# A fused macaron layer on eight cores: iota in two parts, a scaling moved to ScalarE, and new instruction orders

## What was changed

The iota of 1024 columns on GpSimd becomes one of 128 columns between the two halves of `power` and one of 896 behind them; the clearing of `mask_k` now follows the second iota. The transposes of the first two blocks become a step of their own, `T1a`. The scalings of job 4 (the first end FFN) move from VectorE to ScalarE, which needs minus mean times rstd from GpSimd. Job 4 uses PSUM banks 0 and 1 where it used 6 and 7, and the six `oproj` take the banks 6, 7, 4, 5, 6, 7. The lists of all five engines are new in order. VectorE takes both statistics of job 0 ahead of both scalings.

```diff
-WARM = [13, 2, 3, 4, 3, 3, 4, 3, 2, 2, 3, 2, 2]
+WARM = [13, 2, 3, 4, 3, 3, 4, 3, 2, 2, 3, 2]
+ALL_ACT_SCALED = [*ACT_SCALED, END_JOBS[0]]
...
     "pe": """
-        warm warm warm warm warm warm T1 warm K R T1 V K R V T1 G T1 warm T2 G Q K R Q V T2 Q K piece
-        piece Q piece piece R V Q row piece Q piece T2 piece scores scores piece M piece piece av row av
+        warm warm warm warm T1a warm warm T1 warm K R T1 V K R V T1 G T1 warm T2 G Q K R Q V T2 Q K
+        piece piece Q piece R piece V Q row piece Q piece T2 piece scores piece scores M piece piece av
...
-        scores av scores av av scores av early scores av back scores av av av av oproj oproj oproj
-        oproj warm T1 K warm warm V warm R T1 warm K R V
+        early av early scores av scores scores early early scores av back av av av oproj oproj oproj
+        oproj warm T1 warm K R warm V T1 warm K R V
...
     "act": """
-        wmix wmix xT relu xT tanh scale relu tanh scale xT G xT T2 G Q relu tanh Q T2 values Q relu Q
+        wmix xT wmix relu xT tanh scale relu tanh scale xT G xT T2 G Q relu tanh Q T2 values Q relu Q
...
-        exp exp exp exp z exp exp exp exp exp exp exp exp exp exp exp exp early exp exp z xT relu xT
-        tanh relu tanh
+        exp exp exp exp exp z exp exp exp exp exp exp exp exp exp exp exp exp early exp exp z scale xT
+        relu tanh xT relu tanh
...
     "dve": """
-        first whiten first whiten stats.a stats.a scale.a shift stats.a update stats.b shift update
-        masks scale.b valid stats.b mix low Q scale.b mix Q update low Q stats.b piece piece piece Q
+        first first whiten whiten stats.a stats.a scale.a shift stats.a update stats.b shift update
+        masks valid scale.b stats.b mix low Q scale.b mix Q update low Q stats.b piece piece piece Q
...
-        low_p oproj low_p low_p low_p low_p low_p low_p low_p edge low_p edge early low_p low_p stats.a
-        recip oproj recip oproj recip scale.a recip oproj oproj stats.a scale.a update update
+        divide low_p low_p oproj low_p low_p low_p edge low_p low_p edge low_p low_p early low_p stats.a
+        recip oproj recip oproj recip oproj recip oproj stats.a scale.a update update
...
     "pool": """
-        power power masks rstd.a rstd.a less rstd.a less rstd.b unit diff diff unit rstd.b values less
+        power masks power masks rstd.a rstd.a less rstd.a less rstd.b unit diff diff unit rstd.b values
...
-            banks = {0: (0, 1, 2, 3, 0), 1: (4, 5, 6, 7, 4), END_JOBS[1]: (2, 3, 6, 7, 0)}
+            banks = {0: (0, 1, 2, 3, 0), 1: (4, 5, 6, 7, 4), END_JOBS[0]: (0, 1, 0, 1, 0), END_JOBS[1]: (2, 3, 6, 7, 0)}
...
-            return (6, 7, 6, 7, 4, 5)[n]
+            return (6, 7, 4, 5, 6, 7)[n]
...
+                elif step == "T1a":
+
+                    bank = take(ffn_bank("T1", 0), s_xT, 1)
+                    pe.wait_ge(s_xn0, 1)
+                    for i in range(2):
+                        mm = pe.transpose(bank[:, i * TB:i * TB + TB], xn[:, 0, i, :], ident[:, :])
+                    mm.then_inc(s_t10, 1)
...
-                    act.wait_ge(s_nmr, ACT_SCALED.index(n) + 1)
+                    if n == END_JOBS[0]:
+                        act.wait_ge(s_end_nmr, 1)
+                    else:
+                        act.wait_ge(s_nmr, ACT_SCALED.index(n) + 1)
...
+                    if n == END_JOBS[0]:
+                        for rows, t in parts:
+                            mm = pool.tensor_scalar(nmr[0:rows, n, t], mv[0:rows, 0, n, t, 0], -1.0, None, ALU.mult)
+                        mm.then_inc(s_end_neg, 1)
                     for rows, t in parts:
                         mm = pool.tensor_tensor(rs[0:rows, k, n, t], ve[0:rows, k, n, t], minus_half[0:rows, t], ALU.pow)
                     mm.then_inc(s_rs[kind], 1)
+                    if n == END_JOBS[0]:
...
+                        for rows, t in parts:
+                            mm = pool.tensor_tensor(nmr[0:rows, n, t], nmr[0:rows, n, t], rs[0:rows, 0, n, t], ALU.mult)
+                        mm.then_inc(s_end_nmr, 1)
...
+                    part = (slice(0, TB), slice(TB, HR * TB))[n]
+                    pool.iota(count[:, part], pattern=[[1, part.stop - part.start]], base=part.start,
+                              channel_multiplier=0, allow_small_or_imprecise_dtypes=True).then_inc(s_count, 1)
+                    if n == 0:
+                        continue
                     pool.memset(mask_k[:, :], 0.0).then_inc(s_tmpp, 1)
-                    pool.iota(count[:, :], pattern=[[1, HR * TB]], base=0, channel_multiplier=0,
-                              allow_small_or_imprecise_dtypes=True).then_inc(s_count, 1)
```

More of the change, by code:

```diff
@@ L148 @@
     "pe": """
-        warm warm warm warm warm warm T1 warm K R T1 V K R V T1 G T1 warm T2 G Q K R Q V T2 Q K piece
-        piece Q piece piece R V Q row piece Q piece T2 piece scores scores piece M piece piece av row av
-        piece piece M piece piece scores scores T2 piece scores piece av piece Q piece Q row av piece
-        scores Q piece Q piece scores piece scores piece scores Q av piece Q av scores row scores scores
-        av piece piece av av piece piece scores piece av piece scores piece piece av scores av piece
@@ L154 @@
[L154 to L163, removed]
@@ L164 @@
-        scores av oproj av scores scores oproj av av scores scores av av early early scores scores early
-        scores av scores av av scores av early scores av back scores av av av av av oproj oproj oproj
-        oproj warm T1 K warm warm V warm R T1 warm K R V
+        warm warm warm warm T1a warm warm T1 warm K R T1 V K R V T1 G T1 warm T2 G Q K R Q V T2 Q K
+        piece piece Q piece R piece V Q row piece Q piece T2 piece scores piece scores M piece piece av
+        row av piece piece M scores piece piece scores T2 piece scores piece av piece Q piece scores row
@@ new lines @@
+        Q av piece piece Q scores piece av scores piece Q piece Q av scores piece scores Q scores row
+        scores av piece piece av av piece piece scores piece scores piece scores piece av piece av piece
+        scores piece av piece scores piece scores scores piece av av row av piece av scores piece piece
+        av scores piece av piece av piece scores scores piece av piece scores piece av scores piece av
+        piece scores scores scores piece av piece av scores row scores av piece av piece av piece av av
@@ new lines @@
+        piece av scores scores piece scores piece scores piece scores scores piece av av piece av piece
+        scores av piece scores piece scores piece scores piece scores av row av piece av av scores piece
+        av piece scores av piece scores piece av piece scores av piece scores piece scores av scores
+        scores piece av piece av scores piece av scores scores piece av scores piece av av piece piece
+        av scores av piece scores scores row av av scores av piece scores scores av av piece piece av
@@ L167 @@
+        scores av scores piece scores scores av piece scores av av piece av scores av scores scores av
+        scores row av av scores scores scores av av scores av scores av scores av av scores scores
+        scores av oproj scores av oproj av scores scores av av scores scores av scores av scores av av
+        early av early scores av scores scores early early scores av back av av av av oproj oproj oproj
+        oproj warm T1 warm K R warm V T1 warm K R V
     """,
     "act": """
-        wmix wmix xT relu xT tanh scale relu tanh scale xT G xT T2 G Q relu tanh Q T2 values Q relu Q
@@ L175 @@
-        tanh relu tanh
+        wmix xT wmix relu xT tanh scale relu tanh scale xT G xT T2 G Q relu tanh Q T2 values Q relu Q
+        tanh Q row values Q T2 exp exp M row z M exp T2 exp Q row exp Q Q exp exp Q exp Q exp z Q row
+        exp exp exp exp exp exp exp z values exp row exp exp exp exp values exp z exp exp exp exp exp
+        exp row exp exp exp exp exp z exp exp exp exp exp row exp exp exp exp exp exp z exp exp exp exp
+        exp exp exp exp exp exp row exp exp exp exp exp exp z exp exp exp exp exp exp row exp exp exp
@@ L176 @@
+        exp exp exp exp exp z exp exp exp exp exp exp exp exp exp exp exp exp early exp exp z scale xT
+        relu tanh xT relu tanh
     """,
     "dve": """
-        first whiten first whiten stats.a stats.a scale.a shift stats.a update stats.b shift update
-        masks scale.b valid stats.b mix low Q scale.b mix Q update low Q stats.b piece piece piece Q
-        piece scale.b neg update Q piece piece Q low edge piece edge piece neg piece piece stats.b piece
-        piece scale.b piece piece piece low piece edge neg piece piece Q Q piece piece edge piece Q
@@ L182 @@
[L182 to L191, removed]
@@ L192 @@
-        low_p low_p low_p edge low_p divide low_p low_p divide low_p low_p recip low_p oproj low_p recip
-        low_p oproj low_p low_p low_p low_p low_p low_p low_p edge low_p edge early low_p low_p stats.a
```

(66 more changed lines are left out.)

## The program it belongs to

```python
x = x + 0.5 * ffn(layernorm(x))
x = x + attn(layernorm(x))
x = x + 0.5 * ffn(layernorm(x))

# ffn, x of shape [1, 2048, 128], x_prev = x one token back (zero for the first)
xr, xk = mu_r * x + (1 - mu_r) * x_prev, mu_k * x + (1 - mu_k) * x_prev
out = sigmoid(xr @ W_r.T) * (square(relu(xk @ W_k.T)) @ W_v.T)

# attn, 16 heads of 64, causal
q, k, v = x @ w_q, x @ w_k, x @ w_v            # per head
y = softmax(mask(q @ k.T / 8)) @ v
return concat(y) @ w_o
```

## Where the time went without the edit

| | before |
|---|---|
| time, median of 3 runs | 190.52 us |
| profiled execution, its own time | 189.08 us |
| its span on the slowest core | 187.3 us |
| spans of the 8 cores | 186.5 to 187.3 us |
| TensorE matmul busy | 179.7 us (96%) |
| VectorE busy | 146.9 us (78%) |
| ScalarE busy | 120.1 us (64%) |
| GpSimd busy | 88.1 us (47%) |
| TensorE's share of the chain of waits | 84% |
| VectorE's share of the chain of waits | 8% |

### Profiler output for the unedited kernel

One profiled execution on the slowest core, in us unless ns is written; L12 is line 12 of the kernel. 1 busy time (PEld: TensorE's weight loads), 2 busy tenths in 40 slices (PEclk: granted clock), 3 DMA queues, 4 the chain that ended last, 5 costly groups with the idle time before them and its releaser, 6 DMA issues.

```text
span 187.3 us, 3865 instructions; the slowest of 8 cores (186.5 to 187.3 us)
## 1 busy us (share of the span) xinstructions
PE 179.7 (96%) x1043; PEld 147.9 (79%) x1045; DVE 146.9 (78%) x437; ACT 120.1 (64%) x295; POOL 88.1 (47%) x137
## 2 busy tenths in 40 slices
PE   7999799898999999999999999999999999999993
PEld 2567679696788888888787788889997878999952
DVE  1578969999899677989899898889995828633862
ACT  3348877456687857648856756586878768645332
POOL 4658561904358963446533333344545636434310
PEclk9999999999999999999999999999999999999999
DMA  5892000000000000000000000040401010000000
GB/s 75 165 358 115 5 0 0 7 0 0 0 5 1 0 11 0 0 0 3 3 0 0 0 3 6 18 100 7 61 15 49 1 14 17 0 5 0 2 3 28
DMA packets 3392, 5.08 MB, mean 27 GB/s; under 512 B 1150, under 2 KB 2220, under 8 KB 3116
## 3 DMA queue, kind: packets, MB, share of 16 engines
q1 hardware_dynamic: 3372, 4.83, 10.8%
HBM read 4.53 MB, written 0.14 MB: 25 GB/s over the span
## 4 chain that ended last, share of the span: by engine, by line
PE 84%; DVE 8%; ACT 2%; issue 2%; POOL 2%; DVEq 0%; POOLq 0%; ACTq 0%
PE ps L630 10%; PE ps L665 9%; PE ps L669 9%; PE ps L666 9%; PE ps L654 9%; PE ps L655 9%; PE ps L656 9%; PE ps L532 6%; PE ps L618 4%; PE ps L679 2%; PE ps L699 2%; PE ps L572 2%; PE ps L577 1%; POOL xd L1095 1%; PE ps L584 1%
## 5 line engine op out<-in xcount | busy, mean ns | idle before, releaser
L1133 POOL TENSOR_TENSOR p_parts<-prob,p_parts 128x192 fp32r<-128x192 f32 (+9 forms) x88 | 59.2, 676 | 72.4 <-ACT p_parts L813 71.6
L812 ACT ACTIVATE prob<-ps 128x512 f32<-128x512 f32 (+8 forms) x88 | 46.2, 524 | 31.3 <-DVE ps L991 9.3
L972 DVE TENSOR_REDUCE most<-ps 128x1 f32<-128x512 f32 (+3 forms) x86 | 51.9, 611 | 6.4 <-PE ps L630 5.2
L813 ACT ACTIVATE p_parts<-ps 128x512 fp32r<-128x512 f32 (+8 forms) x88 | 46.1, 524 | 0.0
L998 DVE TENSOR_TENSOR p_parts<-prob,p_parts 128x320 fp32r<-128x320 f32 (+8 forms) x76 | 35.0, 472 | 8.0 <-ACT p_parts L813 7.6
L665 PE MATMUL ps<-p_parts,vh 128*128 128x512 f32 (+8 forms) x88 | 32.0, 364 | 0.0
L654 PE MATMUL ps<-qh,xh 128*128 128x512 f32 (+8 forms) x88 | 31.9, 362 | 0.0
L666 PE MATMUL ps<-p_parts,vl 128*128 128x512 f32 (+8 forms) x88 | 31.3, 356 | 0.0
L669 PE MATMUL ps<-p_parts,vh 128*128 128x512 f32 (+8 forms) x88 | 31.3, 356 | 0.0
L655 PE MATMUL ps<-qh,xl 128*128 128x512 f32 (+8 forms) x88 | 31.1, 354 | 0.0
L656 PE MATMUL ps<-ql,xh 128*128 128x512 f32 (+8 forms) x88 | 31.1, 354 | 0.0
(11 more groups left out here) (134 smaller groups left out, 250.7 us busy)
## 6 DMA issues: line engine op xcount, KB each, us to landing
wqk<-w_qk SPq DMA_DIRECT2D x1, 1024.0 KB, 9.9
wvo<-w_vo SPq DMA_DIRECT2D x1, 1024.0 KB, 11.7
wqd<-lines SPq DMA_DIRECT2D x4, 256.0 KB, 4.9
xk<-x_slab SPq DMA_DIRECT2D x3, 256.0 KB, 7.2
xk<-x_slab SPq DMA_DIRECT2D x2, 128.0 KB, 2.8
xo<-xk SPq DMA_DIRECT2D x16, 8.0 KB
wf<-w_ffn SPq DMA_DIRECT2D x1, 192.0 KB, 4.1
wqd<-lines SPq DMA_DIRECT2D x1, 128.0 KB, 4.5
```

Source lines behind the costliest of these rows:

```text
L812: act.activation(prob[:, n % NE, off:end], bank, ACT.Exp, scale=SCALE)
L813: act.activation(ph[:, n % NP, off:end], bank, ACT.Exp, scale=SCALE).then_inc(s_ex, 1)
L972: dve.tensor_reduce(most[:, m % 2, tile, part:part + 1], ps[:, mx_bank((step, n)), 0:keys], AX.X, ALU.max).then_inc(s_rd, 1)
L1133: pool.tensor_tensor(pl[tile], prob[whole], ph[tile].bitcast(F32), ALU.subtract).then_inc(s_pp, 1)
```

## Expected

The prediction took TensorE to bound the kernel. With 0 to 0.2 us from the start, 0.3 to 0.4 us from the end and nothing added for the middle, it gained about 0.4 us together: 190.1 us, range 189.2 to 191.0.

## Timing with the edit

Run time stayed within half a per cent, up by 0.28%.

The changed kernel took 190.90 us (median of 20 runs, 189.91 us the fastest) beside 190.36 us for the kernel before (20 runs, 189.62 us the fastest). The ratio is 1.0028, with a 95% interval of 1.0016 to 1.0040: slower by about half a microsecond. I had forecast 190.1 us. The ratios and means in this document leave out the few executions that ran in a slower state, most of them with one die at a lower granted clock (210.86 and 209.87 us in this pair).

The account below looks back on a forecast made before the run.

Parts of the forecast that it names:

- TensorE bounds the middle: From 60 to 100 us: TensorE busy for all of the 40.00 us, so order pays only where TensorE stands still.
- The new order in the middle: Mainly between 20 and 60 us: of about 2.7 us idle up to 60 us, it recovers or loses some tenths.
- the way to the other side: Middle: a step comes before its scores or masks are ready, TensorE stands still, about 191.6 us; slower by over 0.5%: 0.10.
- The start brings nothing: Start: second scaling about a microsecond sooner, but the first real matmul keeps its place; nothing gained, 0 to 0.2 us.
- The end gains 0.3 to 0.4 us: End, where VectorE carries head sums, statistics, scaling and last FFN: the changes there gain 0.3 to 0.4 us.
- Taking the two scalings of the first end FFN from VectorE: End, VectorE's chain: worth 0.56 us, with about 0.25 us given back by reciprocals standing singly ahead of their sums.
- R and T1: End: two TensorE steps whose reversed place saves about 0.1 us.
- The first end FFN did end ahead of the second: End: the ScalarE path for the scalings is longer, with more GpSimd operations, but still ends ahead of the second end FFN.

## Looking back

### Why the prediction was wrong

The prediction was 190.1 us, faster by 0.2%, range 189.2 to 191.0 us. The kernel came out at 190.90 us, slower by 0.28%: inside the range, on the wrong side.

**The main cause.** It is a wait of TensorE for a 2 KB copy, the row of negated maxima that the first scores of one group of queries need. The new list of the sync engine issues a 256 KB copy 2.85 us ahead of that row, where the old list had 6.0 us between them. On 8 of 24 profiled cores with the new distance TensorE stood still for 0.4 to 1.6 us in front of those scores; on 24 cores with the old distance it never did. With two steps of the sync engine's list swapped, so that the big copy leaves near 115 us, none of eight cores waited and the kernel took 190.35 us, 0.9994 of before (0.9973 to 1.0015). In the kernel before, with the big copy held back until 2.09 us ahead of the row, two of eight cores waited, 0.5 and 0.2 us, and the kernel took 1.0022 of before (1.0005 to 1.0039).

What is shown is the wait and what removes it. That it makes the whole of the 0.28% is not shown. At 0.28 us per core on average it just outweighs the 0.25 us that the change gains on an undisturbed core; a second session gave the change 1.0010 (0.9991 to 1.0030), and the kernel before, unchanged, differed from itself by 0.32% in one session. A rival stays open as well. In both kernels TensorE loses time near 22 us on some cores, when loads of the start land late. In two profiles of each kernel a core's time from its first real matmul K to its end averages 176.47 us before and 176.64 us after. Of these 0.17 us the late row makes 0.27 and the gain takes back 0.25; the other 0.15 us are these early waits, and whether the new order has more of them or these executions did by chance, no run settles. On the slowest core of the changed kernel's profile, against its fastest (189.7 and 186.3 us), the late row makes 1.76 us, the later start of K 0.89 us and the early waits 0.75 us. The fair summary is a change that gains about a quarter of a microsecond on every core and loses as much on average, in pieces of 0.4 to 1.6 us on a third of the cores.

**TensorE bounds the middle, so the order there hardly pays.** Right where no wait comes in: from the first real matmul to the start of the last head matmuls an undisturbed core took 164.4 us before and 164.3 us after.

**The new order in the middle, priced at nothing.** This is the step that failed. The prediction said that the order recovers or loses some tenths of 2.7 us of idle time before 60 us, and then added nothing for it to the sum. I looked for what the order does to TensorE's own steps and to those of VectorE. I didn't read the sync engine's list, whose steps cost no engine time and still decide when a row lands. I did name TensorE standing still in the middle as the way to the other side, but for scores and masks that come late and at 1.1 us more time, and gave it a tenth of the chances. The stall came from neither: it stands near 137 us, takes 0.4 to 1.6 us on a third of the cores, and costs 0.28 us per core on average.

**The start brings nothing.** Right, and for the reason given: with both statistics ahead of both scalings the second scaling begins at 6.42 us where it began at 7.59 us, and K, the first real matmul, didn't move for it, since the same 32 warm matmuls (matmuls on zeros) stand in front. It begins at 10.87 us on average on 32 profiled cores with the old lists and at 10.89 us on 32 with the new. What I had not seen is that K's place differs from core to core and from execution to execution, between 10.1 and 11.6 us, by when the warm matmuls go from 0.43 us apart to 0.21 us: on one core at 6.7 us with K at 11.24 us, on another at 4.6 us with K at 10.20 us. The Trainium skill, "TensorE: Matmul & The Clock Gate", Part 1: The HAM clock gate, says that the moment of this change varies from run to run, by half a microsecond either way. That it varies these traces show too, but more widely: 4.6 and 6.7 us on two cores of one execution are 2.1 us apart.

**The end gains 0.3 to 0.4 us.** Right in kind, too large. Taking the two scalings of the first end FFN from VectorE and letting the reciprocals stand singly was priced at 0.31 us. With this alone undone in the changed kernel it showed 0.20 us: from the last head matmuls to the last sum 4.27 us, against 4.48 us with the scalings back on VectorE. The reversed places of two of TensorE's steps there, R and T1, were priced at 0.1 us and brought nothing: from the last sum to the last update it is 5.24 us before and 5.25 us after. The first end FFN did end ahead of the second, as said. TensorE waits 0.6 us for ScalarE's scaling, and by the same 5.25 us that costs nothing.

**A copy queued behind a copy.** On the core that waited most (1.6 us), VectorE's use of the 256 KB copy and TensorE's use of the 2 KB one began 0.02 us apart, and 0.16 us apart on the core that waited 1.2 us, as if the small one had been released with the big one. On the six cores with shorter waits VectorE shows no wait for the big copy, so nothing can be read there. The Trainium skill, "DMA: Bandwidth & Descriptors", Queues, rings and completion order, says that the increment of a copy's semaphore lands only after every earlier write of the same DMA engine. The order of events on those two cores agrees with this, but no run here shows the engines' queues one by one, so the mechanism stays argued.

### What to carry to other kernels

Read the list of the engine that only issues transfers like any other: for every small transfer that the bound engine waits for, look at how long ago the last big one left, and put big ones out as soon as their data are there, not behind a step that waits for something else. When a view of waits names an engine that had been done for a while, look for the DMA. And for an effect under half a per cent, time the unchanged kernel against itself and compare cores by a start that both kernels share, before trusting a ratio of slowest cores.

### What the runs showed of the hardware

- A 2 KB copy that TensorE needs, issued 2.85 us behind a 256 KB copy, came late on some cores and not on others of one execution: from its issue to the scores that use it 1.79 to 1.94 us on six cores, 3.20 us on core 2 and 3.55 us on core 6.
- Eight cores with one program spread by up to 3.4 us (186.3 to 189.7 us). The start of the first real matmul lies between 10.20 and 11.48 us on them.
- Loads of the start that land late cost time near 22 us in both kernels. TensorE waited 0.7 us or more for ScalarE's copy on 9 of 32 cores with the old order and on 12 of 32 with the new. On 3 and 5 of these it waited also for GpSimd, up to 1.8 us, where GpSimd itself had waited 1.8 to 5.4 us for the 1 MB of query weights.
- The column of the granted clock stayed at 1.00 while the warm matmuls ran 0.43 us apart; only their distances show the lower level.
